# Moving the turned row maxima from the ring of score banks to the ring of shifted-score banks in a two-layer attention kernel

**Profiler page.** How to read it: one execution, slowest core, us unless ns; L and a number is a source line. 1 busy time by engine, 2 the same in 40 slices (tenths; PEclk the granted TensorE clock), 3 DMA queues, 4 the chain that set the end, 5 groups by cost and what they waited for, 6 DMA issues and landing times. The chain is left out here.

```text
span 1712.0 us, 30452 instructions
## 1 busy us (share of the span) xinstructions
PE 1650.0 (96%) x10556; PEld 789.4 (46%) x10556; DVE 1070.8 (63%) x2232; ACT 846.5 (49%) x1653; POOL 747.4 (44%) x669
## 2 busy tenths in 40 slices
PE   9899999999998999999999978899999999999998
PEld 5333333333334554878887743233332333336764
DVE  5987888788875763222222248787888787873221
ACT  1377777767772431222222210577766767664443
POOL 5847666766102876221122147867667733000000
PEclk9899999999999999999999988899999999999999
DMA  7544555355317201799999767888887755303000
GB/s 202 82 90 103 114 113 101 89 114 101 64 36 262 94 26 27 244 354 347 350 355 351 275 185 147 155 145 162 166 163 151 148 111 104 80 23 138 0 0 13
DMA packets 121229, 247.51 MB, mean 145 GB/s; under 512 B 24466, under 2 KB 25874, under 8 KB 120724
## 3 DMA queue, kind: packets, MB, share of 16 engines
q1 hardware_dynamic: 90804, 186.21, 41.2%
q0 software_dynamic: 20480, 42.04, 11.9%
q10 hardware_dynamic: 9824, 17.70, 2.9%
HBM read 153.05 MB, written 40.47 MB: 113 GB/s over the span
## 5 line engine op out<-in xcount | busy, mean ns | idle before, releaser
L859 DVE TENSOR_REDUCE a1mx<-a1sc 128x1 f32<-128x512 f32 x512 | 331.5, 683 | 87.3 <-PE a1sc L611 85.1
L859 DVE TENSOR_REDUCE a0mx<-a0sc 128x1 f32<-128x512 f32 x512 | 328.0, 683 | 76.2 <-PE a0sc L611 75.2
L798 ACT ACTIVATE a0probs<-a0st 128x512 f32<-128x512 f32 x512 | 277.6, 594 | 145.6 <-PE a0st L632 143.8
L798 ACT ACTIVATE a1probs<-a1st 128x512 f32<-128x512 f32 x512 | 277.6, 594 | 140.8 <-PE a1st L632 138.0
L1343 PEld LDWEIGHTS m0up<-m0gxT,m0w 128*128 128x128 f32 x1536 | 182.9, 193 | 31.8 <-issue 31.2
L1343 PE MATMUL m0up<-m0gxT,m0w 128*128 128x128 f32 x1536 | 183.7, 277 | 1.6 <-ACT m0gxT L1408 1.6
L1588 POOL DMA_INDIRECT m0gx<-token_rows,m0tokens x64 | 61.0, 954 | 240.6 <-PE m0tp L1322 230.3
L646 PE MATMUL a0o_ps<-a0probs,a0vz 128*32 128x512 f32 x1024 | 137.3, 608 | 0.2 <-ACT a0probs L798 0.2
L646 PE MATMUL a1o_ps<-a1probs,a1vz 128*32 128x512 f32 x1024 | 136.4, 605 | 0.2 <-ACT a1probs L798 0.2
L632 PE MATMUL a1st<-a1qst,a1kst 49*128 49x512 f32 x512 | 130.3, 502 | 5.6 <-DMA a1qst<-a1mrow 5.5
L138 POOL DMA_INDIRECT X<-expert_rows,index x72 | 112.9, 1568 | 51.6 <-DMA X<-expert_rows,index 35.2
(11 more groups left out here) (273 smaller groups left out, 2547.9 us busy)
## 6 DMA issues: line engine op xcount, KB each, us to landing
m0w<-in_gate_up SPq DMA_DIRECT2D x64, 768.0 KB, 6.1
m0w<-in_down SPq DMA_DIRECT2D x64, 256.0 KB, 6.6
expert_rows<-m0eo ACTq DMA_DIRECT2D x64, 256.0 KB, 7.2
a0kst<-a0halves SPq DMA_DIRECT2D x96, 128.0 KB, 4.3
a1kst<-a1halves SPq DMA_DIRECT2D x96, 128.0 KB
a0qst<-a0halves SPq DMA_DIRECT2D x93, 128.0 KB, 4.4
a1qst<-a1halves SPq DMA_DIRECT2D x93, 128.0 KB
m0w<-in_down SPq DMA_DIRECT2D x64, 128.0 KB, 8.3
```

Source lines behind the costliest of these rows:

```text
L798: nc.scalar.activation(probs[g % PROBS][:, 2 * pair + e, :], st[:, n % BANKS, :], ACT.Exp, scale=scale).then_inc(exp_set, 1)
L859: dve.tensor_reduce(mx[q % 2][:, col:col + 1], sc[:, sc_use[gs, j] % BANKS, :], AX.X, ALU.max, negate=True).then_inc(max_set, 1)
```

**Old kernel.**

- time, median of 3 runs: 1714.67 us (1712.54 to 1716.79)
- profiled execution: its time, its span: 1713.77 us, 1712.0 us
- PE busy: 1650.0 us (96%)
- DVE busy: 1070.8 us (63%)
- ACT busy: 846.5 us (49%)
- POOL busy: 747.4 us (44%)
- 1100 to 1500 us (second attention): PE, DVE, ACT busy of 400 us: 392.36, 328.20, 280.50 us
- granted clock in that stretch: 1.00

**Reference program.**

```python
x = x + _L0_xattn_ref(_layernorm(x), ctx_2048, ctx_2048, ...)
x = x + _L0_ffn_ref(_layernorm(x), ...)
x = x + _L1_xattn_ref(_layernorm(x), ctx_2048, ...)
x = x + _L1_ffn_ref(_layernorm(x), ...)

def _L1_xattn_ref(x, c, Wq, bq, Wk, bk, Wv, bv, Wo, bo):
    q = einsum('oc,bct->bot', Wq, x) + bq      # likewise k and v, from c
    # 16 heads of 16 channels, T = S = 512
    scores = einsum('bhkt,bhks->bhts', q, k) * SCALE
    p = softmax(scores, axis=-1)
    out = einsum('bhts,bhks->bhkt', p, v)
    return einsum('oc,bct->bot', Wo, out.reshape(B, H * K, T)) + bo
```

**Modification.** The turned maxima get a place in the ring of `st`, ahead of the second pair of shifted matmuls; maxima 0 take place 0, which is the third bank of `st`. The ring of `sc` holds scores only. ScalarE copies the turned maxima between the two pairs of exponentials of a quad's first step; before, it did so after both pairs and after the copy of the sums of the quad before. The first turning waits for the projection that used the same bank.

```diff
-        sc_use, t_use, user_of = {}, {}, []
-        for gs in range(B * STEPS):
+        st_use, t_use, user_of = {}, {0: 0}, [("t", 0)]
+        for g in range(B * STEPS):
             for j in range(QUAD):
-                if j == 2 and gs % MT == 0 and gs >= MT:
-                    t_use[gs // MT - 1] = len(user_of)
-                    user_of.append(("t", gs // MT - 1))
-                sc_use[gs, j] = len(user_of)
-                user_of.append(("sc", QUAD * gs + j))
-        t_use[B * QUADS - 1] = len(user_of)
-
-        def ring_free(eng, n):
-
-            if n >= BANKS:
-                who, k = user_of[n - BANKS]
-                eng.wait_ge(max_set if who == "sc" else mrow_set, k + 1)
+                if j == 2 and g % MT == 0 and g // MT + 1 < QUADS * B:
+                    t_use[g // MT + 1] = len(user_of)
+                    user_of.append(("t", g // MT + 1))
+                st_use[g, j] = len(user_of)
+                user_of.append(("st", QUAD * g + j))
+
+        def bank_of(place):
+            return st[:, (place + BANKS - 1) % BANKS, :]
+
+        def ring_free(eng, place):
+
+            if place >= BANKS:
+                who, k = user_of[place - BANKS]
+                eng.wait_ge(exp_set if who == "st" else mrow_set, k + 1)
...
                 for e in range(2):
-                    at = ROWS * e
-                    ring_free(pe, sc_use[gs, 2 * pair + e])
-                    pe.matmul(sc[:, sc_use[gs, 2 * pair + e] % BANKS, :],
+                    at, n = ROWS * e, QUAD * gs + 2 * pair + e
+                    if n >= BANKS:
+                        pe.wait_ge(max_set, n - BANKS + 1)
+                    pe.matmul(sc[:, n % BANKS, :],
...
             def turn_max(q):
                 pe.wait_ge(max_set, 16 * (q + 1))
                 ring_free(pe, t_use[q])
-                pe.matmul(sc[0:16, t_use[q] % BANKS, 0:128], mx[q % 2][:], ident[:], start=True, stop=True)\
+                pe.matmul(bank_of(t_use[q])[0:16, 0:128], mx[q % 2][:], ident[:], start=True, stop=True)\
                   .then_inc(t_made, 1)
...
                 for e in range(2):
                     at = ROWS * e
-                    if n + e >= BANKS:
-                        pe.wait_ge(exp_set, n + e - BANKS + 1)
-                    pe.matmul(st[:, (n + e) % BANKS, :], kst[p][at:at + SHIFT_K, i, 128 * mt:128 * (mt + 1)],
+                    ring_free(pe, st_use[g, 2 * pair + e])
+                    pe.matmul(bank_of(st_use[g, 2 * pair + e]), kst[p][at:at + SHIFT_K, i, 128 * mt:128 * (mt + 1)],
...
                 if gs == MT:
+                    pe.wait_ge(*evacuated(*FIRST[7]))
                     turn_max(0)
...
             def step(g):
                 b, quad, at, q = g // STEPS, g // MT % QUADS, g % MT, g // MT
                 exponentials(g, 0)
+                if at == 0 and q + 1 < QUADS * B:
+                    max_rows(q + 1)
                 exponentials(g, 1)
                 if at == 0 and q > 0:
                     sums_out(q - 1)
-                if at == 0 and q + 1 < QUADS * B:
-                    max_rows(q + 1)
```

More of the change, by code:

```diff
@@ L623, in shifted_scores @@
                 b, quad, mt = g // STEPS, g // MT % QUADS, g % MT
-                p, i, n = b % 2, 2 * quad + pair, QUAD * g + 2 * pair
+                p, i = b % 2, 2 * quad + pair
                 if mt == 0 and pair == 0:
@@ L767, in max_rows @@
                     act.wait_ge(mrow_in[q % 2], 32 * (q // 2))
-                nc.scalar.copy(mrow[q % 2][:], sc[0:16, t_use[q] % BANKS, 0:128]).then_inc(mrow_set, 1)
+                nc.scalar.copy(mrow[q % 2][:], bank_of(t_use[q])[0:16, 0:128]).then_inc(mrow_set, 1)
             def unit_out(unit):
@@ L797, in exponentials @@
                         act.wait_ge(pv_done, g - PROBS + 1)
-                    nc.scalar.activation(probs[g % PROBS][:, 2 * pair + e, :], st[:, n % BANKS, :], ACT.Exp,
+                    nc.scalar.activation(probs[g % PROBS][:, 2 * pair + e, :], bank_of(st_use[g, 2 * pair + e]), ACT.Exp,
                                          scale=scale).then_inc(exp_set, 1)
@@ L858, in maximum @@
                 col = 8 * (j % 2) + 4 * (j // 2) + nt
-                dve.tensor_reduce(mx[q % 2][:, col:col + 1], sc[:, sc_use[gs, j] % BANKS, :], AX.X, ALU.max,
+                dve.tensor_reduce(mx[q % 2][:, col:col + 1], sc[:, (QUAD * gs + j) % BANKS, :], AX.X, ALU.max,
                                   negate=True).then_inc(max_set, 1)
```

**Estimate beforehand.** The prediction took TensorE to bound both attention layers. Savings of 15 us and 6 us, 21 us at most, less 1 to 2 us for new waits, gave 1714.7 - 19 = 1695.5 us, between 1689 and 1706.

**After the run.** The kernel now needs 1.6% less time.

The changed kernel took 1688.42 us (median of 4 runs, 1686.94 to 1689.24) against 1715.28 us (4 runs, 1712.54 to 1716.79). The ratio is 0.984, 95% interval 0.983 to 0.986: 27 us less, where 19 us were forecast. The profiled execution took 1688.26 us with a span of 1686.5 us.

A forecast was written before the change was run, and what follows sets the result against it.

The forecast's parts named there:

- TensorE is the bound: In both attention layers: TensorE sets the pace, busy 392 of 400 us in the steady stretch; an undisturbed half step takes 1.66 us.
- 1 to 2 us of new waits: Taken off the gain for new small waits where VectorE or the misc bank holds TensorE anyway.
- the wait for the late copy: Second half step after a turning, 1.95 us: waiting for ScalarE's copy of the turned maxima costs 0.29 us x 51 = 15 us.
- the copy fits where it was put: On ScalarE ahead of the second pair of exponentials: the 0.25 us copy fits into 0.78 us of idle time.
- the price of the missing score bank: First half step after a turning, 1.75 us: one score bank less for two matmuls costs 0.09 us x 62 = 6 us.
- The rival on the slower side: ScalarE arrives late; each boundary pays copy plus one exponential, 0.79 us x 62 = 49 us, about 1743 us; slower given 0.03.

**Why the prediction was right in its direction and too small in its size.**

**The cause.** TensorE sets the pace of both attentions. It works in half steps of two shifted, two plain score and eight column matmuls, 1.66 us when undisturbed, and it lost time behind nearly each of the 62 turnings of the row maxima. In the half step right after the turning, the fourth score matmul waited for VectorE's maximum of the second, because the turned tile held one of three score banks; 60 turnings lost time here. In the next half step, a score matmul waited for ScalarE's late copy of the turned tile; the trace records this at 44 turnings. At an ordinary turning these two made the two half steps 3.70 us where 3.32 us is undisturbed. The change took both away: 28.1 us in those half steps over the program, 15.1 in the first ones and 13.0 in the second, of which 3.5 us came back in others and 24.6 us stayed. The kernel went from 1715.28 to 1688.42 us.

**Right: TensorE is the bound, and nothing else takes over.** The prediction let the whole excess of the half steps turn into time, but for 1 to 2 us of new waits; 3.5 us came back, nearly all of it in quad 0 of batches 0 and 7 of the first attention and in a few half steps of batches 4, 5 and 7 of the second. What set those is open. The sum over the attentions (24.6 us) and the earlier start (0.9 us) make 25.5 us, all that the span lost (1712.0 to 1686.5 us).

**Right in its mechanism, 2 us too large: the wait for the late copy, 15 us.** The prediction multiplied 0.29 us by the 51 recorded waits. These lie at 44 turnings, as seven have it twice, at the weight load and at the matmul behind it; 44 x 0.29 us = 12.8 us, and 13.0 us was measured. With the copy made early and the tile left in the score ring, the second half steps became 13.5 us shorter, both attentions 11.8 us, and the kernel took 1702.57 us against 1712.25 us.

**Right: the copy fits where it was put.** It was forecast to fall into 0.78 us of idle time on ScalarE. It took 0.26 us there with 0.34 us idle ahead and 0.17 us behind, and the exponentials began 0.54 us after their matmuls as before.

**Wrong: the price of the missing score bank, "0.09 us x 62 = 6 us". This is the step that failed.** It measured 15.1 us. The 0.09 us was read at one turning at which VectorE was on time, and 25 of the turnings are of that kind, 2.0 us together. At 12 turnings of the first attention, in quads 1 and 3 of batches 0 to 6, VectorE had first waited for a projection and shuffled it (0.76 us), its maxima were late, and the half step cost 2.25 us in place of 1.66 us at most of them: 0.57 to 0.59 us more at each, 7.0 us together. With this shuffle put behind the maxima, and nothing else changed, these half steps fell by 0.5 us, most of them to 1.75 us, which shows the cause. With the early copy alone and the tile still in the score ring nearly all stayed at 2.25 us; with the tile moved as well nearly all fell to 1.67 us. 19 other turnings cost 0.14 to 0.3 us, 3.6 us together, and four single ones 0.45 to 1.1 us, 2.7 us together; the causes of these were not taken apart, and two turnings cost nothing.

The total of the recorded waits for the maxima would not have given this price: it was 12.5 us in the first attention and 18.4 us in the second, which has no such turning, and with the shuffle moved it was still 12.5 us. Their places would: 13 of these waits, 5.4 us, stand in the half steps right behind the turnings of quads 1 and 3.

**The two waits stand in for each other.** Where the first half step was 2.25 us long, the late copy was over in time and, at 11 of these 12 turnings, no wait for it is recorded. When the shuffle was moved, 0.50 us left the first half step and 0.30 us came back in the second, as the wait for the copy. So an ordinary turning costs 0.37 us in all and one with the shuffle 0.58 us, and the sum has to be made by turning, not by kind of wait.

**The rival on the slower side.** The prediction named a late ScalarE, 0.79 us at each of 62 turnings, 1743 us. It did not come. The order on ScalarE was what kept a loss of this kind away: with the tile in the shifted ring and the copy left late, TensorE stood 0.54 us before the next shifted pair at each turning and the kernel took 1725.45 us, slower than before by 0.6% (interval 0.4 to 0.9%).

**Range.** It ended at 1689 us and the time is 1688.42 us. Term by term, 6 us was 15.1 us, 15 us was 13.0 us, the 1 to 2 us taken off were 3.5 us, and 0.9 us came ahead of the first attention. The errors of the second and third term offset part of that of the first.

The Trainium skill, page "PSUM — Partial Sum Buffer", section "The four PSUM rules", says that a matmul's output fits in one bank and that a bank holds 512 fp32 values in each partition. This case agrees: a score tile of 128x512 f32 is one bank, and the turned tile, 16x128, took one whole place of three while it lived. The same page, section "PSUM bank collisions raise a hardware error", tells that two engines may not touch the same bank and 32-partition quadrant at once. No run here put the turned tile beside another in one bank.

The page "TensorE: Matmul & The Clock Gate" of the Trainium skill, section "Step-by-step: what each phase is for", says that weight loads are pulled ahead of matmuls in flight, when their row groups don't conflict or the load goes to the background weight buffer. The trace agrees that loads run ahead: with the bank free, the two score loads take 0.19 us together and begin 0.23 us before their first matmul (1394.26 and 1394.49 us), while the shifted pair of 1394.15 us, 0.50 us long, still runs. Where the second load waits for its bank, with the early copy alone, the two take 0.40 us, and the half step is 0.09 us longer.

**What to carry to other kernels.**

A small tile that takes a place in a ring of large ones costs that ring a bank for as long as its reader leaves it there. Here it was cheaper in the ring whose reader is the same engine, with the read moved to the first idle stretch behind the write. Either half alone falls short: the early read gave 10 us (1702.57 against 1712.25 us), the move lost 13 us (1725.45 against 1712.25 us), and both gave 27 us (1688.42 against 1715.28 us). To price a shortened ring, add up the start-to-start times of all repetitions, sorted by what the reading engine did just before. One clean repetition shows the least it can cost. Recorded waits are counted by place: one event can have two of them, and one that has none may hide behind a longer wait.

**What was not expected of the hardware.**

At nearly all turnings the half steps repeat to about 0.02 us across kernels: the ordinary turning is 1.75 and 1.95 us in the kernel before and in the one with the moved shuffle, and the long one is 2.25 us in the kernel before and in the one with the early copy alone. Whole runs vary far more, 1709.01 to 1719.59 us in ten runs of one kernel. A difference of some tenths of a microsecond in a repeated pattern is therefore read from two traces where the total time can't tell it.
